# One attention layer's score products grouped by step, its value products moved to other banks, and its first projections moved across the batch boundary

## The chip, the cores and the metric

The kernel runs on one core of a Trainium2 chip. The metric is the device time of one execution in microseconds (us). The time before is 3672.24 us, the median of three executions (3670.72 to 3673.39). Differences under about 0.2% of it, 7 us, can't be told from no change.

## The reference, cut to what matters

Two attention layers follow each other on an image batch of 8 x 512 channels x 1024 positions. The change touches the first layer only:

```python
n = _group_norm(x, gn_w, gn_b)                      # 32 groups
qkv = jnp.einsum('dc,bchw->bdhw', qkv_w, n).reshape(B, 8, 3 * 64, H, W)
q, k, v = jnp.split(qkv, 3, axis=2)                 # 8 heads of 64
attn = jnp.einsum('bnchw,bncyx->bnhwyx', q, k) * scale
attn = softmax over the 1024 keys
o = jnp.einsum('bnhwyx,bncyx->bnchw', attn, v).reshape(B, C, H, W)
return jnp.einsum('dc,bchw->bdhw', out_w, o) + out_b[None, :, None, None] + x
```

The second layer is an attention with one head of 512 channels over the first one's result.

## The kernel before, in words

All five engines run programs of their own, written out in order by hand, and meet through semaphores. `over_batches` unrolls batch 0, loops over batches 1 to 6 and unrolls batch 7.

Every product is made of three matmuls of rounded parts (`three`): high by high, low by high, high by low. ScalarE (ACT) copies a result out of PSUM as its high part, and VectorE (DVE) then subtracts that from the result to get the low part.

In `attend_heads` (the first layer), a batch has 32 steps, named s. A step is 128 queries of a pair of heads; its two heads are e = 0 and 1. For each:

- `scores(s, e)` (L741, L742): six matmuls that contract over 64 rows only. The operand lies in rows 0 to 63 and 64 to 127, and each pair of matmuls uses one half for keys 0 to 511 and the other for keys 512 to 1023. The result fills one of the two halves of `slot`, a ring in PSUM (`Slots`) that scores, values (V), group statistics (GN) and output (OUT) share in a written order (`order`).
- `maxima` (DVE, L951), `exponentials` (ACT, L859), `inverses` (DVE, L957) and `normalise` (GpSimd, POOL, L1030) make probabilities of it.
- Two steps later (LAG), as item c = s - 2, `turn_item` (L755) transposes the probabilities in four parts a = 0 to 3 through two PSUM banks `turn`. `turn_his` (ACT, L867) and `turn_los` (DVE, L961) split them, and three parts later (BEHIND) `mix_item` (L771) multiplies them by the values into one half of a `mix` bank.
- `sides` (ACT, L877, L880), `add_sides` (POOL, L1036), `half_his` (ACT, L885) and `half_los` (POOL, L1040) gather the result; the last two once in four steps.

Into most steps one quarter of a Q or K projection is put (`project`, 12 matmuls into the other half of `mix`, split by `item_hi` and `item_lo`); `items_at` says which. The last two Q quarters of a pair stand in that pair's first two steps (LATER). The values are made in the first two steps (`project_v`, 24 matmuls of 512 columns into a `slot` half, four times) and the output at the end (`project_out`). The next batch's statistics, group norm and normalised tiles are spread over the steps: half a tile's statistics in every second step from 4 on, GN at 21 and 22, `norm.power` and `norm.coefficients` at 22, tiles at 25 to 28. SyncE issues all loads and stores in one order; among them are `load_vo`, which fetches the value weights for the next batch, one quarter after each finished output quarter, and `copy_q`.

Of the kernel before, what the change touches and what calls it, by code (L numbers as in the profile page):

```python
# [11 lines left out]
P = 128  # L12
# [8 lines left out]
HALF = 512  # L21
# [412 lines left out]
def attend_heads(nc, x, x1, scratch, vecs, ident, norm, n_hi, n_lo):  # L434

    with ExitStack() as ctx:
# [51 lines left out]
        proj_full, proj_hi, proj_read = sem("proj_full"), sem("proj_hi"), sem("proj_read")  # L488
        slot_full = sem("slot_full")
# [17 lines left out]
        AHEAD = (K, K + 1, K + 2, K + 3, Q, Q + 1)  # L507
        LATER = (Q + 2, LATE)
        PER_PAIR = (K, K + 1, Q, Q + 1, K + 2, K + 3) + LATER
        ITEMS = PAIRS * len(PER_PAIR)  # L510

        def items_at(s, last):

            g, t = s // JT, s % JT
            if g < PAIRS and t < 2:
                return [(g, LATER[t])]
            if g + 1 < PAIRS:
                return [(g + 1, PER_PAIR[t - 2])]
            if last or s < NEXT_AT:
                return []  # L520
            return [(PAIRS, AHEAD[s - NEXT_AT])]

        def item_number(b, g, n):

            if g == PAIRS:
                return item_number(b + 1, 0, n)
            return b * ITEMS + ((AHEAD + LATER) if g == 0 else PER_PAIR).index(n) + len(PER_PAIR) * g
# [16 lines left out]
        ring = Slots([], order(False), ("V", "S"), ("V", "GN", "OUT"))  # L544
# [6 lines left out]
        def half_of(h):  # L551

            return slice(h % 2 * HALF, (h % 2 + 1) * HALF)

# [20 lines left out]
        def _(sp):  # L575
# [29 lines left out]
            for n in (Q, Q + 1):  # L605
                copy_q(0, 0, n)

            def body(b, last):
# [30 lines left out]
                for g in range(PAIRS):  # L639
                    copy_q(b, g, Q + 2)  # L640
                    if g + 1 < PAIRS or not last:
                        q_next(g)
                    copy_q(b, g, LATE)
                    if g == 0:
                        sp.wait_ge(slot_full, r.full(b, ("V", JT // 2 - 1)))
# [22 lines left out]
                if not last:  # L668
                    k_turned(PAIRS)
                    k_next(PAIRS)  # L670
                    for n in (Q, Q + 1):
# [16 lines left out]
        def _(pe):  # L688
            def project(b, s, g, n):
# [4 lines left out]
                else:  # L694
                    wait(pe, mix_read, b * STEPS + max(0, s - 3))
                    pe.wait_ge(proj_read, number)
                if n in (K, K + 2):
# [14 lines left out]
            def body(b, last):  # L712
                r = ring_last if last else ring

                def project_v(i):

                    r.wait_free(pe, act_released, dve_released, b, ("V", i))
                    for kt in range(KT):
                        if i == 0:
                            pe.wait_ge(v_loaded[kt], b * 16 + 16)  # L720
                        for jj in range(2):
                            js = slice((2 * i + jj) * P, (2 * i + jj + 1) * P)
                            mm = three(nc, slot[:, r.slot(("V", i)), jj * HALF:(jj + 1) * HALF],
                                       n_hi[:, kt, js], n_lo[:, kt, js],
                                       w_vo[:, kt, 0, :], w_vo[:, kt, 1, :], kt == 0, kt == KT - 1)
                    mm.then_inc(slot_full, 1)
# [19 lines left out]
                def turn_item(c, a):  # L746
# [4 lines left out]
                    wait(pe, turn_lo, b * BANKS + (n - 1))  # L751
# [7 lines left out]
                def mix_item(n):  # L759
# [4 lines left out]
                    if n == 0:  # L764
                        pe.wait_ge(dve_released, r.dve_done(b, ("V", JT // 2 - 1)))
# [29 lines left out]
                for s in range(LAG):  # L795
                    scores(s, 0)
                    for g, n in items_at(s, last):
                        project(b, s, g, n)
                    scores(s, 1)
                    project_v(2 * s)  # L800
                    project_v(2 * s + 1)
                for s in range(LAG, STEPS + LAG):
                    c = s - LAG
                    for a in range(TURNS):
                        turn_item(c, a)
                        if TURNS * c + a >= BEHIND:
                            mix_item(TURNS * c + a - BEHIND)
                        if s == MEANS_AT and a == 2:
                            group_stats(s, norm.mean_matmul)
                        if s == VARS_AT and a == 2:  # L810
                            group_stats(s, norm.var_matmul)
                        if s < STEPS and a % 2 == 0:
                            scores(s, a // 2)
                        if a == 1:
                            for g, n in items_at(s, last):
                                project(b, s, g, n)
                for n in range(BANKS - BEHIND, BANKS):
                    mix_item(n)
                for g, n in items_at(STEPS + LAG, last):
                    project(b, STEPS + LAG, g, n)  # L820
# [10 lines left out]
        def _(act):  # L831
# [8 lines left out]
            def body(b, last):  # L840
                r = ring_last if last else ring

                def v_hi(i):
                    act.wait_ge(slot_full, r.full(b, ("V", i)))
                    for jj in range(2):
                        src = slot[:, r.slot(("V", i)), jj * HALF:(jj + 1) * HALF].rearrange("p (g e d) -> p g e d", g=PAIRS, e=2)
# [800 lines left out]
```

## Time and profile before

| | before |
|---|---|
| median of the runs | 3672.24 us |
| the profiled execution | 3666.43 us |
| its span | 3664.6 us |
| PE (TensorE matmul) busy | 3475.9 us, 95% |
| DVE busy | 2141.9 us, 58% |
| ACT busy | 1825.5 us, 50% |
| POOL busy | 994.6 us, 27% |
| mean granted TensorE clock | 0.982 |

The profile comes from one execution. The busy time of PE has modelled ends of pipelined matmuls, so that a busy PE isn't one that streams without a pause. Times in rows are counted from the start of the span. The first layer lies ahead of about 2540 us, the second behind it. A duration of an instruction contains some 0.09 us that the next one on its engine overlaps.

### The profile page before, as it was taken

To read this page: it belongs to the slowest core of one execution; us is meant where nothing else is said; L and a number is where in the kernel's file an instruction comes from. 1 tells how busy PE (TensorE), PEld (TensorE's weight loads), DVE (VectorE), ACT (ScalarE), POOL (GpSimd) and SP (SyncE) were. 2 spreads that over 40 slices of the span, in tenths; PEclk is the share of its full clock that TensorE was granted. 3 is DMA by queue.
4 is the path that set the end of the run, shared out by engine and by line. 5 is a ranking of instruction groups with operands and counts; after the bars stand their busy time and mean duration, and the time that the engine had idled before them with its cause. 6 is when DMAs were issued, how large, how long until landed. Compare 5 with 4: busy or idle time off the path is not lost. (4 is left out here: it accounts for less than half of the span.)

```text
span 3664.6 us, 66640 instructions
## 1 busy us (share of the span) xinstructions
PE 3475.9 (95%) x23680; PEld 2976.6 (81%) x23680; DVE 2141.9 (58%) x3559; ACT 1825.5 (50%) x3447; POOL 994.6 (27%) x852
## 2 busy tenths in 40 slices
PE   5999999999999899999999999989999999999999
PEld 3787787787788788778778778769898898988988
DVE  2487487487478568658748748753444434444442
ACT  2477377377477567657737737732121221212211
POOL 1235135144234324424414514511010111101100
PEclk8999999999999999999999999999999999999999
DMA  7321421422322322232142141121111211112101
GB/s 262 102 70 47 136 67 51 129 58 65 111 67 67 113 67 60 86 94 67 53 130 64 53 133 55 51 101 50 58 41 64 69 48 58 41 64 70 47 24 35
DMA packets 132882, 277.31 MB, mean 76 GB/s; under 512 B 19520, under 2 KB 85184, under 8 KB 130752
## 3 DMA queue, kind: packets, MB, share of 16 engines
q1 hardware_dynamic: 132544, 272.83, 23.7%
q8 instruction: 209, 3.42, 0.4%
q14 instruction: 129, 1.06, 0.1%
HBM read 193.09 MB, written 46.14 MB: 65 GB/s over the span
## 5 line engine op out<-in xcount | busy, mean ns | idle before, releaser
L1030 POOL TENSOR_SCALAR probs<-probs,inverse 128x1024 f32<-128x1024 f32 x512 | 574.4, 1122 | 1340.4 <-DVE inverse L957 1338.1
L859 ACT ACTIVATE probs<-slot,neg_max 128x1024 f32<-128x1024 f32 x512 | 570.4, 1114 | 404.5 <-DVE neg_max L951 404.5
L961 DVE TENSOR_TENSOR pt_lo<-turn,pt_hi 128x512 fp32r<-128x512 f32 x1024 | 700.8, 687 | 70.0 <-ACT pt_hi L867 56.1
L867 ACT ACTIVATE pt_hi<-turn 128x512 fp32r<-128x512 f32 x1024 | 609.8, 596 | 201.9 <-PE turn L755 199.7
L755 PE MATMUL turn<-tables,probs 128*128 128x128 f32 x4096 | 646.4, 280 | 38.2 <-DVE pt_lo L961 24.1
L755 PEld LDWEIGHTS turn<-tables,probs 128*128 128x128 f32 x4096 | 449.1, 140 | 234.5 <-issue 146.6
L951 DVE TENSOR_REDUCE neg_max<-slot 128x1 f32<-128x1024 f32 x512 | 624.4, 1220 | 25.2 <-PE slot L742 20.2
L771 PE MATMUL mix<-pt_hi,vt 128*128 128x256 f32 x2048 | 494.9, 323 | 13.0 <-DVE k_lo L928 10.4
L741 PE MATMUL slot<-k_hi,q_own 64*128 64x512 f32 x1024 | 453.4, 443 | 12.0 <-DVE probs L967 9.2
L742 PE MATMUL slot<-k_hi,q_other 64*128 64x512 f32 x1024 | 454.9, 444 | 0.0
L771 PE MATMUL mix<-pt_lo,vt 128*128 128x256 f32 x2048 | 409.8, 281 | 0.0
L1562 POOL TENSOR_SCALAR probs<-probs,inverse 128x1024 f32<-128x1024 f32 x64 | 71.8, 1122 | 964.4 <-DVE inverse L1474 964.4
L771 PEld LDWEIGHTS mix<-pt_hi,vt 128*128 128x128 f32 x2048 | 309.3, 191 | 18.3 <-DVE k_lo L928 10.4
L771 PEld LDWEIGHTS mix<-pt_lo,vt 128*128 128x128 f32 x2048 | 315.2, 189 | 0.0
L429 PE MATMUL mix<-pt_hi,v_hi 128*128 128x256 f32 x1024 | 297.3, 290 | 14.4 <-DVE y L1487 13.0
L429 PE MATMUL mix<-n_hi,w_qk 128*128 128x256 f32 x1024 | 295.9, 289 | 15.3 <-DMA w_qk<-w_split_dram 8.2
L430 PE MATMUL mix<-pt_lo,v_hi 128*128 128x256 f32 x1024 | 294.6, 288 | 0.0
L431 PE MATMUL mix<-pt_hi,v_lo 128*128 128x256 f32 x1024 | 294.4, 287 | 0.0
L431 PE MATMUL mix<-n_hi,w_qk 128*128 128x256 f32 x1024 | 292.2, 285 | 0.0
L430 PE MATMUL mix<-n_lo,w_qk 128*128 128x256 f32 x1024 | 291.8, 285 | 0.0
L741 PEld LDWEIGHTS slot<-k_hi,q_own 64*128 64x128 f32 x1024 | 188.2, 184 | 105.0 <-issue 21.0
L1367 ACT ACTIVATE pt_hi<-turn 128x512 fp32r<-128x512 f32 x128 | 76.4, 598 | 363.0 <-PE turn L1274 363.0
(139 smaller groups left out, 7257.4 us busy)
## 6 DMA issues: line engine op xcount, KB each, us to landing
x_in<-x SPq DMA_DIRECT2D x120, 512.0 KB, 4.2
w_qk<-w_split_dram SPq DMA_DIRECT2D x96, 512.0 KB, 3.7
w_vo<-w_split_dram SPq DMA_DIRECT2D x64, 512.0 KB, 4.9
q_other<-q_own SPq DMA_DIRECT2D x256, 128.0 KB, 2.4
probs<-x SPq DMA_DIRECT2D x32, 512.0 KB, 5.0
x<-probs SPq DMA_DIRECT2D x32, 512.0 KB, 6.1
y<-x SPq DMA_DIRECT2D x32, 512.0 KB, 4.3
out<-y SPq DMA_DIRECT2D x32, 512.0 KB, 3.0
```

What stands on the lines that cost most here:

```text
L429: nc.tensor.matmul(out, w_hi, m_hi, start=first, stop=False)
L430: nc.tensor.matmul(out, w_hi, m_lo, start=False, stop=False)
L431: return nc.tensor.matmul(out, w_lo, m_hi, start=False, stop=last)
L741: nc.tensor.matmul(first, q_own[own, part, qs], k[own, g % 2, 0:HALF], start=(n == 0), stop=(n == 2))
L742: mm = nc.tensor.matmul(second, q_other[other, part, qs], k[other, g % 2, HALF:N], start=(n == 0), stop=(n == 2))
L755: mm = nc.tensor.transpose(turn[:, a % 2, jj, t * P:(t + 1) * P], probs[:, tile_of(2 * (c // 2) + t, c % 2), j * P:(j + 1) * P], ident)
L771: mm = nc.tensor.matmul(mix[:, c % 2, 0:QU], vt[:, 2 * a + jj, h, :], part[:, a, jj, :], start=(k == 0 and a + jj == 0), stop=(k == 1 and ...
L859: nc.scalar.activation(probs[:, k, :], slot[:, r.slot(("S", i, e)), :], ACT.Exp, bias=neg_max[:, k:k + 1], accum_out=total[:, k:k + 1]).th ...
L867: nc.scalar.activation(pt_hi[:, a], turn[:, a % 2], ACT.Copy).then_inc(turn_hi, 1)
L951: nc.vector.tensor_reduce(neg_max[:, k:k + 1], slot[:, r.slot(("S", i, e)), :], AX_X, ALU.max, negate=True).then_inc(max_ready, 1)
L961: nc.vector.tensor_tensor(pt_lo[:, a], turn[:, a % 2], f(pt_hi[:, a]), ALU.subtract).then_inc(turn_lo, 1)
L1030: nc.gpsimd.tensor_scalar(probs[:, k, :], probs[:, k, :], inverse[:, k:k + 1], 1.0, ALU.mult, ALU.mult).then_inc(probs_ready, 1)
```

## The change

Three edits, all in the first layer:

1. In each step the 12 score matmuls of both heads stand in a row, ahead of the step's transposes. ACT, DVE and POOL are written in an order to suit. GN stands behind both scores of its step in the ring.
2. The values are made in eight pieces of one bank each. They go through the two banks of `turn` and the two of `mix`, not through `slot`, with semaphores of their own; they stand at the batch's start in the order V0 V1, both scores of step 0, V2 V3 V4, both scores of step 1, V5 V6 V7.
3. The last two Q quarters of the first pair, which stood in steps 0 and 1, are made at the end of the batch before, between parts of the output product. SyncE's `copy_q` and weight load for them stand there too, ahead of `load_vo`.

```diff
-        AHEAD = (K, K + 1, K + 2, K + 3, Q, Q + 1)
-        LATER = (Q + 2, LATE)
-        PER_PAIR = (K, K + 1, Q, Q + 1, K + 2, K + 3) + LATER
+        AHEAD = (K, K + 1, K + 2, K + 3, Q, Q + 1, Q + 2, LATE)
+        PER_PAIR = (K, K + 1, Q, Q + 1, K + 2, K + 3, Q + 2, LATE)
...
             if g < PAIRS and t < 2:
-                return [(g, LATER[t])]
+                return [(g, PER_PAIR[t - 2])] if g else []
...
                 items.append(("S", s, 0))
+                items.append(("S", s, 1))
                 if s in (MEANS_AT, VARS_AT):
                     items.append(("GN", s))
-                items.append(("S", s, 1))
-                if s < LAG:
-                    items += [("V", 2 * s), ("V", 2 * s + 1)]
...
+        def v_bank(v):
+
+            return mix[:, v % 2] if v % 4 >= 2 else turn[:, v % 2].rearrange("p a n -> p (a n)")
...
@@ sync, at the batch's end
-                    for n in (Q, Q + 1):
-                        copy_q(b, PAIRS, n)
+                    copy_q(b, PAIRS, Q)
                 for m in range(KT):
                     residual(m)
+                if not last:
+                    copy_q(b, PAIRS, Q + 1)
+                    copy_q(b, PAIRS, Q + 2)
+                    q_next(PAIRS)
+                    copy_q(b, PAIRS, LATE)
                 for m in range(KT):
                     if not last:
                         sp.wait_ge(slot_full, r.full(b, ("OUT", m)))
                         load_vo(m, W_V, v_loaded)
@@ tensor
-                for s in range(LAG):
-                    scores(s, 0)
+                project_v(0)
+                project_v(1)
+                scores(0, 0)
+                scores(0, 1)
+                project_v(2)
...
+                for s in range(LAG, STEPS + LAG):
+                    c = s - LAG
+                    if s < STEPS:
+                        scores(s, 0)
+                        scores(s, 1)
+                    turn_item(c, 0)
...
+                if not last:
+                    project(b, STEPS + LAG, PAIRS, Q + 1)
                 for m in range(2):
                     project_out(m, range(PAIRS - 1))
+                if not last:
+                    project(b, STEPS + LAG + 1, PAIRS, Q + 2)
                 for m in range(2):
                     project_out(m, [PAIRS - 1])
+                if not last:
+                    project(b, STEPS + LAG + 2, PAIRS, LATE)
                 for m in range(2, KT):
                     project_out(m, range(PAIRS))
@@ gpsimd
-                    if LAG < s <= STEPS:
-                        normalise(s - 1, 1)
-                    if s < STEPS:
+                    if s < LAG:
                         normalise(s, 0)
-                    if s < LAG:
+                        normalise(s, 1)
+                    if LAG <= s < STEPS:
+                        normalise(s, 0)
+                    if LAG <= s < STEPS:
                         normalise(s, 1)
                     if c >= 2 and c % 2 == 0:
                         add_sides(c // 2 - 1)
```

The order on DVE around the middle of a batch before, one step from one `maxima` of head 0 to the next (L951 maxima, L961 turn_los, L957 inverses, L928 item_lo):

```order
L951 TENSOR_REDUCE neg_max<-slot 128x1
L961 TENSOR_TENSOR pt_lo<-turn,pt_hi 128x512
L957 RECIPROCAL inverse<-total 128x1
L928 TENSOR_TENSOR k_lo<-mix,k_hi 128x256
L961 TENSOR_TENSOR pt_lo<-turn,pt_hi 128x512
L951 TENSOR_REDUCE neg_max<-slot 128x1
L961 TENSOR_TENSOR pt_lo<-turn,pt_hi 128x512 x2
```

and the same step now (L989 maxima, L999 turn_los, L995 inverses, L970 item_lo):

```order
L989 TENSOR_REDUCE neg_max<-slot 128x1
L999 TENSOR_TENSOR pt_lo<-turn,pt_hi 128x512
L989 TENSOR_REDUCE neg_max<-slot 128x1
L999 TENSOR_TENSOR pt_lo<-turn,pt_hi 128x512
L995 RECIPROCAL inverse<-total 128x1
L970 SCALAR_TENSOR_TENSOR q_own<-mix,q_own 128x256
L995 RECIPROCAL inverse<-total 128x1
L999 TENSOR_TENSOR pt_lo<-turn,pt_hi 128x512 x2
```

Head 1's maximum has moved ahead of the second split, and its inverse, which stood in the next step, ahead of the third and fourth.

On ACT in one of the steps with `half_his` before (L867 turn_his, L859 exponentials, L835 item_hi, L877 and L880 sides, L885 half_his), the step's end and the next one's start:

```order
L835 ACTIVATE k_hi<-mix 128x256
L867 ACTIVATE pt_hi<-turn 128x512
L877 ACTIVATE side<-mix 64x256
L880 ACTIVATE o_mid<-mix 64x256
L867 ACTIVATE pt_hi<-turn 128x512
L885 ACTIVATE o_hi<-o_mid 128x512
L867 ACTIVATE pt_hi<-turn 128x512
L859 ACTIVATE probs,total<-slot,neg_max 128x1024
```

and now (L900 turn_his, L892 exponentials, L870 item_hi, L910 and L913 sides, L918 half_his):

```order
L870 ACTIVATE k_hi<-mix 128x256
L900 ACTIVATE pt_hi<-turn 128x512
L892 ACTIVATE probs,total<-slot,neg_max 128x1024
L900 ACTIVATE pt_hi<-turn 128x512
L910 ACTIVATE side<-mix 64x256
L913 ACTIVATE o_mid<-mix 64x256
L918 ACTIVATE o_hi<-o_mid 128x512
L900 ACTIVATE pt_hi<-turn 128x512 x2
```

Head 1's exponential stands between the third and fourth splits of its own step, and the copies of `sides` behind the fourth, directly ahead of `half_his`.

## Rows read from the trace of the kernel before

**Rows 1.** Groups by line and form: busy us, mean ns, idle before, its releasers.

```profile
L429 PE MATMUL slot<-w_vo,n_hi 128*128 128x512 f32 x256 | 104.0, 406 | 25.0 <-ACT probs L859 25.0
L1036 POOL TENSOR_TENSOR o_mid<-o_mid,side 128x256 f32<-128x256 f32 x128 | 93.8, 733 | 85.7 <-ACT o_mid L880 74.8
```

**Rows 2.** Busy time by stage, batch 1, then batch 2's first three steps.

```profile
core 0: us, PE busy (x) PEld busy (x) DVE busy (x) ACT busy (x) POOL busy (x), PEclk, DMA share, GB/s
398.67:437.90 39.23, 36.46 (x197) 28.44 (x196) 17.20 (x27) 13.62 (x26) 5.61 (x5) 1.00 0.44 148
437.90:567.20 129.30, 129.30 (x1010) 109.81 (x1010) 107.07 (x176) 102.65 (x203) 52.10 (x49) 1.00 0.22 60
567.20:590.36 23.16, 22.49 (x174) 18.82 (x173) 17.54 (x37) 17.12 (x35) 9.73 (x9) 1.00 0.19 58
590.36:635.39 45.03, 40.20 (x301) 32.39 (x300) 36.05 (x56) 37.11 (x69) 26.33 (x20) 1.00 0.17 48
687.60:730.80 43.20, 38.05 (x196) 29.58 (x196) 16.00 (x26) 13.61 (x26) 5.60 (x5) 0.96 0.39 133
```

**Rows 3.** Timeline of PE, step 11 of batch 1: start, us, instruction.

```profile
499.67 0.49 PE L741 MATMUL slot<-k_hi,q_own 64*128 64x512 f32 x1
500.01 0.39 PE L741 MATMUL slot<-k_lo,q_own 64*128 64x512 f32 x1
...
500.24 0.39 PE L741 MATMUL slot<-k_hi,q_own 64*128 64x512 f32 x1
...
500.57 0.66 PE L755 MATMUL turn<-tables,probs 128*128 128x128 f32 x4
...
501.30 0.40 PE L771 MATMUL mix<-pt_lo,vt 128*128 128x256 f32 x2
501.54 0.60 PE L755 MATMUL turn<-tables,probs 128*128 128x128 f32 x4
501.90 0.48 PE L771 MATMUL mix<-pt_hi,vt 128*128 128x256 f32 x2
502.22 0.40 PE L771 MATMUL mix<-pt_lo,vt 128*128 128x256 f32 x2
502.55 0.50 PE L741 MATMUL slot<-k_hi,q_own 64*128 64x512 f32 x1
...
504.42 0.28 PE L429 MATMUL mix<-n_hi,w_qk 128*128 128x256 f32 x1
...
505.86 0.60 PE L755 MATMUL turn<-tables,probs 128*128 128x128 f32 x4
...
506.86 0.49 PE L741 MATMUL slot<-k_hi,q_own 64*128 64x512 f32 x1
```

**Rows 4.** The same step's timeline, other engines; idle before and releaser in brackets.

```profile
501.26 0.60 ACT L867 ACTIVATE pt_hi<-turn 128x512 fp32r<-128x512 f32 x1 [0.34 <-PE turn L755]
501.90 0.68 DVE L961 TENSOR_TENSOR pt_lo<-turn,pt_hi 128x512 fp32r<-128x512 f32 x1
504.00 1.23 DVE L951 TENSOR_REDUCE neg_max<-slot 128x1 f32<-128x1024 f32 x1
505.26 1.11 ACT L859 ACTIVATE probs<-slot,neg_max 128x1024 f32<-128x1024 f32 x1 [0.53 <-DVE neg_max L951]
506.50 0.16 DVE L957 RECIPROCAL inverse<-total 128x1 f32<-128x1 f32 x1 [0.67 <-ACT probs L859]
506.86 1.12 POOL L1030 TENSOR_SCALAR probs<-probs,inverse 128x1024 f32<-128x1024 f32 x1 [1.47 <-DVE inverse L957]
```

**Rows 5.** Batch 2's first values on PE; landing of four w_vo loads before them.

```profile
693.89 0.49 PE L429 MATMUL slot<-w_vo,n_hi 128*128 128x512 f32 x1 [2.81 <-ACT probs L859]
...
694.83 0.63 PE L429 MATMUL slot<-w_vo,n_hi 128*128 128x512 f32 x1
DMA to landing us min/median/max: 3.5/4.7/5.7
```

**Rows 6.** Timeline, POOL at step 22 of batch 1.

```profile
582.99 1.02 POOL L397 TENSOR_TENSOR norm_rstd<-norm_var_eps,tables 128x4 f32<-128x4 f32 x1
```

More of the change, by code:

```diff
@@ L604, in _ @@
             load_qk(K_SLOT, W_QK + 3)
-            for n in (Q, Q + 1):
+            for n in QS:
                 copy_q(0, 0, n)
+            sp.wait_ge(proj_full, item_number(0, 0, LATE) + 1)
+            load_qk(Q_SLOT, W_QK + 2)
             def body(b, last):
@@ L639, in body @@
                 for g in range(PAIRS):
[L640 to L643, printed above, removed]
+                    if g > 0:
+                        copy_q(b, g, Q + 2)
+                        if g + 1 < PAIRS or not last:
+                            q_next(g)
+                        copy_q(b, g, LATE)
                     if g == 0:
-                        sp.wait_ge(slot_full, r.full(b, ("V", JT // 2 - 1)))
+                        sp.wait_ge(v_full, b * JT + JT)
                         for c in range(4):
@@ L713, in body, with project_v @@
                 r = ring_last if last else ring
-                def project_v(i):
-                    r.wait_free(pe, act_released, dve_released, b, ("V", i))
+                def project_v(v):
+                    if v >= 4:
+                        pe.wait_ge(v_read, b * JT + (v - 3))
+                    elif v >= 2:
+                        wait(pe, mix_read, b * STEPS)
+                        pe.wait_ge(proj_read, b * ITEMS + len(AHEAD))
+                    elif v == 0:
+                        wait(pe, turn_lo, b * BANKS)
+                    js = slice(v * P, (v + 1) * P)
                     for kt in range(KT):
-                        if i == 0:
+                        if v == 0:
                             pe.wait_ge(v_loaded[kt], b * 16 + 16)
[L721 to L726, printed above, removed]
+                        mm = three(nc, v_bank(v), n_hi[:, kt, js], n_lo[:, kt, js],
+                                   w_vo[:, kt, 0, :], w_vo[:, kt, 1, :], kt == 0, kt == KT - 1)
+                    mm.then_inc(v_full, 1)
                 def scores(s, e):
@@ L798, in body @@
                         project(b, s, g, n)
[L799 to L816, printed above, removed]
+                    turn_item(c, 2)
@@ L915, in body @@
                 sides(STEPS - 1)
-                for g, n in items_at(STEPS + LAG, last):
-                    item_hi(b, STEPS + LAG, g, n)
+                if not last:
+                    item_hi(b, STEPS + LAG, PAIRS, Q + 1)
                 half_his(HALVES - 1)
+                if not last:
+                    item_hi(b, STEPS + LAG + 1, PAIRS, Q + 2)
+                    item_hi(b, STEPS + LAG + 2, PAIRS, LATE)
             over_batches(act, body)
@@ L1014, in body @@
                         norm.tile_mid(dve, b + 1, s - NORM_AT, x_in[:, (s - NORM_AT) % 2])
-                for g, n in items_at(STEPS + LAG, last):
-                    item_lo(b, STEPS + LAG, g, n)
-                for m in range(KT):
-                    residual(m)
+                if not last:
+                    item_lo(b, STEPS + LAG, PAIRS, Q + 1)
+                    item_lo(b, STEPS + LAG + 1, PAIRS, Q + 2)
+                residual(0)
+                residual(1)
+                if not last:
+                    item_lo(b, STEPS + LAG + 2, PAIRS, LATE)
+                residual(2)
+                residual(3)
             over_batches(dve, body)
```

140 lines of the change are left out of this document (86 added, 54 removed).

## The prediction

> **What bounds the kernel now.** I read the groups by line first: DVE, ACT and POOL have hundreds of us free, so PE is the suspect. The table of stages then cuts a batch into pieces [rows 2]. The reader is to see three kinds. Steps 3 to 20 (129.30 us, 7.18 each) show PE busy through the whole stretch. Steps 24 to 29 (45.03 us) show it busy for 40.20: in steps without a projection, and with the norm's tiles, DVE and ACT are late. The start (three steps) takes 39.23 us in batch 1 and 43.20 in batch 2, with PE idle for 3 to 5 us.
>
> The timeline of PE says what a busy step consists of [rows 3]. The three pairs of a 64-row block start at 499.67, 500.01 and 500.24: 0.34 for the first, 0.23 for the second, 0.33 until the transposes (500.57). Mixing to transposing takes 0.24 (501.30 to 501.54), transposing to mixing 0.36, first to second mix pair 0.32, and second pair to a score block 0.33 (502.22 to 502.55). A transpose and mix behind a block takes 0.97 (500.57 to 501.54), against 0.36 + 0.32 + 0.24 = 0.92. A block thus costs more than its three streamed pairs: 0.09 to enter, 0.11 in its first pair, 0.10 to leave, 0.05 behind, some 0.34 us.
>
> These pauses show a pipeline emptied at each switch between 64 and 128 rows. The Trainium skill (TensorEngine Tiling (Array Packing), Key Properties) says that a change of tiling mode drains the engine. It also says (TensorE: Matmul & The Clock Gate, "What overlaps and what doesn't") that a weight load overlaps running matmuls only if the row groups differ. By that rule the seam of the joined blocks, where rows 64 to 127 end one head and begin the next, would expose a load; my fourth case carries that.
>
> **Score blocks joined.** 12 matmuls in a row make one entry and one exit where there were two: 0.34 us off each step, 7.18 to 6.84 where PE sets the pace. 18 steps x 8 batches x 0.34 would be 49 us. But DVE, ACT and POOL now run in another order, so I lay one step out from the intervals of [rows 3, 4], with the first score matmul at 0. PE: transposes at 1.6, 2.55, 4.9 and 5.8, the projection from 3.5, next block at 6.84. From start to dependent start: transposes to turn_his 0.64 to 0.69 (500.57 to 501.26), turn_his to turn_los 0.64, maximum to exponential 1.26, exponential to inverse 1.24, inverse to normalise 0.36 [rows 4]. One behind another, an engine spends the duration less 0.09.
> - ACT: turn_his 2.3 and 3.2, exponential of head 0 at 3.7, item_hi 5.1, third turn_his 5.55, exponential of head 1 at 6.06, fourth turn_his 7.2, sides until 8.3.
> - DVE: the inverse of head 1 can't start before 7.3, and two turn_los stand behind it until 8.6, so the next step's maximum starts at 8.6 (1.8 in its own frame); second turn_los 4.6, item_lo 5.5. PE wants these for its fourth transposes (5.8) and the mix behind them (6.2, for which item_lo must have ended). It just fits, with 0.2 to spare, and the score block's wait on head 1's exponential (7.2 against 7.6) fits too. So plain steps get their 0.34.
> - Steps with half_his (6, 10, 14, 18 and three later): normalise of head 1 starts at 7.66 and add_sides (0.73) [rows 1] only behind it, so half_his starts at 9.7, not 8.3. turn_his, turn_los, maximum, turn_los follow a step later, all 1.06 late; PE waits 0.7. Four of these: +2.9.
> - Even steps with statistics: 0.55 to 0.75 more on DVE ahead of the maximum: 0.15 to 0.35 late on PE, five of these: +1.5.
> Steps 3 to 20: 18 x 6.84 + 2.9 + 1.5 = 127.5, against 129.3 [rows 2]: -1.8 per batch.
>
> **Group norm at steps 21 to 23.** GN now follows both scores in the ring, so the next scores' head 0 lands in the half of head 1 and waits for its exponential, and head 1 waits until DVE, behind its last turn_los, has read GN: 0.4 and 0.9 us, twice. At step 22 norm.power (1.02) [rows 6] stands on POOL behind head 1's normalise, add_sides and half_los, and DVE waits for it before it may take the maximum of step 23. From the block of step 22: normalise 8.5 to 9.6, add_sides 10.5, half_his, half_los 12.5, power 13.5, coefficients 14.0, then the chain maximum, turn_los, maximum, turn_los, item_lo, mix, next block at 18.7. Before, steps 21 to 23 took 23.16; now 7.25 + 18.7 = 25.95: +2.8 per batch.
>
> **Steps 24 to 31.** 24 and 25 take 6.84. Behind a norm tile (ACT 1.1, behind half_his and sides; DVE 0.7 behind that) the next maximum is 1.7 later than in a plain step; the loop block, turn_his, turn_los, maximum, turn_los, transposes, block then gives about 8.0, 9.5, 7.3 and 7.5 for 26 to 29. Sum 46.0 against 45.03: +1.0. Steps 30 and 31: one 0.34 won, one lost with half_his: 0.
>
> **Values and the start.** The four V items waited for `slot`: 25.0 us in all [rows 1], 2.81 in batch 2, and behind that wait V matmuls take 0.63 [rows 5] while the stage's mean granted clock is 0.96 [rows 2], that is, part of it at 1.2 GHz. V now waits for no exponential, and the late first maximum of the loop's batches lies under V0 and V1. The new start: 96 V matmuls at 0.23 (the interval of a 512-column pair) = 22.1, two joined blocks at 1.8 = 3.6, step 2 with fewer mixes, bound by turn_los: 6.5; sum 32.2. Before: 3 x 39.2 (batches 0, 1 and 7, outside the loop's jump back) + 5 x 43.2 = 333.6. After: 257.6.
> What comes back: two projections of 1.44 (504.42 to 505.86) [rows 3] per batch at its end, 8 x 2.88 = 23.0. There nothing else is late: item_lo and half_his lie under 36 output matmuls (8.2 us), the residuals under the LATE projection.
> And a new wait: V0 stands directly behind the last output quarter, at whose end SyncE issues the last quarter of the value weights. It lands 3.5 to 5.7 us after issue [rows 5], issued some 0.4 behind. V0 wants it 9 matmuls (2.1) after its start, and PE itself loses about 2 in the loop's jump. Stall: 5 x 1.5 + 2 x 2.5 = 12.6. SyncE's copy_q and weight load ahead of load_vo cost nothing: they end about 4 us after the LATE projection starts, and V0 needs the first quarter only 10 us later.
> Start and end: 333.6 - 257.6 - 23.0 - 12.6 = 40.4 us won.
>
> **Sum.** -40.4 + 8 x (-1.8 + 2.8 + 1.0) = -24 us. The profiled execution took 3666.4, 5.8 below the median of the runs (3672.2), so 3642 there and 3648 for the runs. Most comes from the start; the joined blocks win 49 us in the steps and lose them to the others' order.
>
> **Rivals.**
> 1. *The waits on POOL and DVE are hidden.* For it: in the table DVE and ACT are busy for 107 and 103 of 129.3 us, so there is room. Against it: the chains above are latencies, not loads. If half_his, statistics, GN and tiles cost no more than before: -40.4 - 8 x (6.1 + 0.7 + 0.7) = -100: 3572. Half of it 3610.
> 2. *DVE's order sets the pace of every step (slower).* Place: the inverse of head 1 ahead of two turn_los and the next maximum. The spare is 0.2 us at item_lo. From a chain 0.5 us longer than mine on, a step has lost its 0.34; if 0.9 longer, 20 steps x 8 lose another 0.4 beyond it, and the time is 3648 + 160 x 0.7 = 3760; at 0.6 longer, 3648 + 160 x 0.4 = 3712. For it: the chain has seven links of which each may carry 0.05 more. Against it: each link is an interval read from rows.
> 3. *The weights' wait lets the clock fall.* [rows 5] show matmuls at half clock behind an idle of 2.81. The new wait follows the jump's idle: some 9 matmuls at 0.2 more, 1.8 us, and landing at its maximum, 1.5 more: 7 x 3.3 = 23: 3671, no change.
> 4. *The seam is no seam.* If the first pair of the second head still shows 0.34, a step wins 0.23: in the 26 steps or so per batch that PE bounds, 0.11 x 26 x 8 = 23: 3671.
>
> **Chances.** Forecast 0.50, rival 1 0.17, rival 2 0.11, rival 3 0.11, rival 4 0.11. About 0.2% (7 us) is what a measurement can tell from no change. Faster by more (below 3665): the forecast 0.46, rival 1 0.17, 3 and 4 together 0.11: 0.74. Same: 0.04 + 0.10 = 0.14. Slower: rival 2 and a little of 3: 0.12. The forecast's own range is 3630 to 3665; with half of rival 1 and with rivals 3 and 4, 3600 to 3678.
>
> **What would show it.** Joined blocks with starts 0.34, then 0.23 five times. Steps 3 to 20 in about 127.5 us with releasers "ACT pt_hi" and "DVE pt_lo" ahead of transposes in steps 7, 11, 15 and 19; POOL's norm_rstd about 13 us behind step 22's block; V0's fourth quarter released by the w_vo DMA. Wrong would be: PE busy through steps 3 to 20 in 123 us (rival 1), every step with a PE gap ended by k_lo or pt_lo (rival 2), V matmuls of 0.63 in each batch (rival 3), or a first pair of 0.34 at the seam (rival 4).

## The result, and the profile after

The changed kernel takes 3718.24 us (median of four, 3717.25 to 3722.73); the kernel before took 3671.48 beside it. The ratio is 1.0138, 95% interval 1.0123 to 1.0153: 47 us slower, where the prediction had 3648 and a range that ended at 3678. The prediction was wrong in its sign.

The span grew by 51.8 us. The page of the changed kernel, its first lines and the line of the granted clock:

```profile
span 3716.4 us, 66349 instructions
PE 3467.7 (93%) x23680; PEld 3021.9 (81%) x23680; DVE 2068.9 (56%) x3559; ACT 1845.2 (50%) x3447; POOL 992.1 (27%) x852
...
PEclk8999999999999999999999999989999999999999
```

PE's busy time is 8 us less, yet the span is longer: PE stands idle more. Which of its instructions it idles ahead of is told by the costliest groups. Of the changed kernel (busy us, mean ns, then idle before and its releaser):

```profile
L773 PE MATMUL turn<-tables,probs 128*128 128x128 f32 x4096 | 652.8, 283 | 114.8 <-DVE pt_lo L999 113.5
...
L892 ACT ACTIVATE probs<-slot,neg_max 128x1024 f32<-128x1024 f32 x512 | 569.7, 1113 | 157.5 <-PE turn L773 85.0
```

And the same two of the kernel before:

```profile
L859 ACT ACTIVATE probs<-slot,neg_max 128x1024 f32<-128x1024 f32 x512 | 570.4, 1114 | 404.5 <-DVE neg_max L951 404.5
...
L755 PE MATMUL turn<-tables,probs 128*128 128x128 f32 x4096 | 646.4, 280 | 38.2 <-DVE pt_lo L961 24.1
```

PE now waits 114.8 us ahead of transposes, where it waited 38.2. And the exponential has a new releaser. Before, it waited only for its maximum; now 85.0 us of its wait end with PE's transposes.

The table of stages says where. Batch 2 of the changed kernel: values to the block of step 3, then steps 3 to 20, 21 to 23, 24 to 29, from step 30 to the output, the output (same columns as [rows 2]):

```profile
714.10:740.50 26.40, 25.56 (x143) 20.16 (x142) 13.92 (x23) 12.83 (x24) 5.41 (x5) 1.00 0.21 77
740.50:868.70 128.20, 126.28 (x1010) 110.03 (x1009) 100.04 (x173) 101.84 (x199) 51.34 (x49) 1.00 0.21 60
868.70:895.70 27.00, 22.69 (x173) 19.56 (x173) 17.25 (x36) 17.52 (x35) 10.48 (x11) 0.96 0.20 59
895.70:945.40 49.70, 42.09 (x303) 35.60 (x302) 34.34 (x55) 37.93 (x69) 26.28 (x20) 0.92 0.15 44
945.40:976.80 31.40, 29.27 (x226) 26.99 (x226) 18.36 (x31) 21.49 (x44) 8.74 (x9) 0.95 0.20 53
976.80:1003.80 27.00, 24.86 (x122) 20.71 (x121) 6.38 (x7) 1.67 (x4) 1.62 (x2) 1.00 0.68 217
```

(The first stretch leaves out the first values, some 7 us.) Against [rows 2], 3 to 20 went from 129.30 to 128.20, 21 to 23 from 23.16 to 27.00, 24 to 29 from 45.03 to 49.70. And the granted clock: 0.96, 0.92 and 0.95 in the last three of these stretches of the steps, where the kernel before has 1.00. By the trace's record of the granted clock, the core spent 247.9 us at 1.2 GHz in 50 spells, before 135.7 us in 26. Of these, 119.5 us lie between the block of step 3 and the first output matmul of a batch, where the kernel before had none.

All eight batches together, in us. "Start and end" is the time until the first batch's start, the stretches from each start to the block of step 3, and from each first output matmul to the next batch. The last three columns are runs of the next section.

| stage | before | forecast | after | values only | half late | four edits |
|---|---|---|---|---|---|---|
| start and end | 644.7 | 604.3 | 609.1 | 609.8 | 612.0 | 613.7 |
| steps 3 to 20 | 1034.4 | 1020 | 1027.1 | 1034.4 | 1010.8 | 999.5 |
| steps 21 to 23 | 185.1 | 207.5 | 215.3 | 185.2 | 193.3 | 184.7 |
| steps 24 to 29 | 359.1 | 367 | 402.9 | 359.1 | 385.6 | 353.8 |
| step 30 | 56.6 | 56.6 | 56.1 | 56.6 | 56.3 | 55.9 |
| step 31 to the output | 162.7 | 162.7 | 186.3 | 162.8 | 174.7 | 169.4 |

The first rows came near. Steps 24 to 29 and the stretch behind step 31 cost 67.4 us together where 8 were forecast.

**The joined block is as forecast.** PE, step 11 of batch 1, one row of each pair:

```profile
500.19 0.50 PE L756 MATMUL slot<-k_hi,q_own 64*128 64x512 f32 x1
500.53 0.39 PE L756 MATMUL slot<-k_lo,q_own 64*128 64x512 f32 x1
500.76 0.39 PE L756 MATMUL slot<-k_hi,q_own 64*128 64x512 f32 x1
...
501.23 0.39 PE L757 MATMUL slot<-k_lo,q_other 64*128 64x512 f32 x1
501.46 0.39 PE L757 MATMUL slot<-k_hi,q_other 64*128 64x512 f32 x1
501.78 0.66 PE L773 MATMUL turn<-tables,probs 128*128 128x128 f32 x4
```

0.34, then 0.23 also across the seam, then 0.32 into the transposes. But step 10, just ahead of it, shows the block broken in two:

```profile
492.12 0.66 PE L773 MATMUL turn<-tables,probs 128*128 128x128 f32 x4
493.18 0.50 PE L756 MATMUL slot<-k_hi,q_own 64*128 64x512 f32 x1
...
493.75 0.39 PE L756 MATMUL slot<-k_hi,q_own 64*128 64x512 f32 x1
494.07 0.49 PE L756 MATMUL slot<-k_hi,q_own 64*128 64x512 f32 x1
494.40 0.39 PE L756 MATMUL slot<-k_lo,q_own 64*128 64x512 f32 x1
```

The second head starts 0.32 behind the third pair and pays 0.33 once more. It waited for `slot`, and that for an exponential on ACT:

```profile
491.65 0.60 ACT L900 ACTIVATE pt_hi<-turn 128x512 fp32r<-128x512 f32 x1
492.81 1.12 ACT L892 ACTIVATE probs<-slot,neg_max 128x1024 f32<-128x1024 f32 x1 [0.57 <-PE turn L773]
```

Head 1's exponential could have started at 492.24 and waited until the fourth transposes (492.12 + 0.66) were through. `exponentials` writes into one of six tiles of probabilities (KEPT), and in odd steps the tile's last reader is the fourth transposes of the same step. This wait stands in the kernel's text and not in my layout.

**Where the half output meets a norm tile.** Steps 26 and 27 of batch 1. PE, then ACT, POOL and DVE:

```profile
620.50 1.11 PE L773 MATMUL turn<-tables,probs 128*128 128x128 f32 x4 [2.05 <-DVE pt_lo L999]
621.27 0.78 PE L789 MATMUL mix<-pt_hi,vt 128*128 128x256 f32 x2
...
630.02 0.66 PE L773 MATMUL turn<-tables,probs 128*128 128x128 f32 x4 [2.35 <-DVE pt_lo L999]
...
624.85 0.74 POOL L1087 TENSOR_TENSOR o_mid<-o_mid,side 128x256 f32<-128x256 f32 x1
...
625.62 0.63 ACT L918 ACTIVATE o_hi<-o_mid 128x512 fp32r<-128x512 f32 x1 [0.85 <-POOL o_mid L1087]
626.16 1.23 ACT L413 ACTIVATE n_hi<-x_in,norm_b,norm_a 128x1024 fp32r<-128x1024 f32 x1
...
627.43 0.81 DVE L419 TENSOR_SCALAR x_in<-x_in,norm_a,norm_b 128x1024 f32<-128x1024 f32 x1 [2.66 <-ACT n_hi L413]
628.15 1.22 DVE L989 TENSOR_REDUCE neg_max<-slot 128x1 f32<-128x1024 f32 x1
```

Read from the bottom up: the maximum of step 27 starts at 628.15, because DVE waited 2.66 us for the tile's high part; ACT wrote that behind `half_his`, which waited for POOL's sum. PE waits 2.35 us in the end. The transposes of 620.50 take 1.11 instead of 0.66 and the mixes 0.78 instead of 0.48: the clock is at its lower level.

### The profile page after: what moved, and what is told of

It is laid out like the page before. It is cut to its first block and busy times, and to the rows that moved or that the text cites. A ratio compares the mean times of both kernels' runs of the same rounds, so it can differ in the third digit from the quotient of the medians.

```text
span 3716.4 us, 66349 instructions
## 1 busy us (share of the span) xinstructions
PE 3467.7 (93%) x23680; PEld 3021.9 (81%) x23680; DVE 2068.9 (56%) x3559; ACT 1845.2 (50%) x3447; POOL 992.1 (27%) x852
## 5 line engine op out<-in xcount | busy, mean ns | idle before, releaser
L773 PE MATMUL turn<-tables,probs 128*128 128x128 f32 x4096 | 652.8, 283 | 114.8 <-DVE pt_lo L999 113.5
L999 DVE TENSOR_TENSOR pt_lo<-turn,pt_hi 128x512 fp32r<-128x512 f32 x1024 | 681.3, 684 | 71.0 <-ACT pt_hi L900 70.8
L900 ACT ACTIVATE pt_hi<-turn 128x512 fp32r<-128x512 f32 x1024 | 605.1, 598 | 216.1 <-PE turn L773 202.5
L773 PEld LDWEIGHTS turn<-tables,probs 128*128 128x128 f32 x4096 | 465.7, 143 | 237.8 <-DVE pt_lo L999 197.4
L892 ACT ACTIVATE probs<-slot,neg_max 128x1024 f32<-128x1024 f32 x512 | 569.7, 1113 | 157.5 <-PE turn L773 85.0
L989 DVE TENSOR_REDUCE neg_max<-slot 128x1 f32<-128x1024 f32 x512 | 620.2, 1214 | 0.0
L789 PE MATMUL mix<-pt_hi,vt 128*128 128x256 f32 x2048 | 506.6, 329 | 0.0
L756 PE MATMUL slot<-k_hi,q_own 64*128 64x512 f32 x1024 | 424.2, 443 | 16.2 <-ACT probs L892 7.9
L757 PE MATMUL slot<-k_hi,q_other 64*128 64x512 f32 x1024 | 423.4, 443 | 0.0
L789 PEld LDWEIGHTS mix<-pt_lo,vt 128*128 128x128 f32 x2048 | 324.7, 195 | 0.0
L789 PEld LDWEIGHTS mix<-pt_hi,vt 128*128 128x128 f32 x2048 | 319.5, 197 | 2.2 <-DVE pt_lo L999 1.5
L429 PE MATMUL mix<-pt_hi,v_hi 128*128 128x256 f32 x1024 | 296.6, 290 | 14.4 <-DVE y L1539 13.0
L756 PEld LDWEIGHTS slot<-k_hi,q_own 64*128 64x128 f32 x1024 | 197.1, 192 | 118.3 <-ACT probs L892 44.1
L995 DVE RECIPROCAL inverse<-total 128x1 f32<-128x1 f32 x512 | 81.2, 159 | 350.7 <-ACT probs L892 349.3
```

The source lines that it names most:

```text
L429: nc.tensor.matmul(out, w_hi, m_hi, start=first, stop=False)
L756: nc.tensor.matmul(first, q_own[own, part, qs], k[own, g % 2, 0:HALF], start=(n == 0), stop=(n == 2))
L757: mm = nc.tensor.matmul(second, q_other[other, part, qs], k[other, g % 2, HALF:N], start=(n == 0), stop=(n == 2))
L773: mm = nc.tensor.transpose(turn[:, a % 2, jj, t * P:(t + 1) * P], probs[:, tile_of(2 * (c // 2) + t, c % 2), j * P:(j + 1) * P], ident)
L789: mm = nc.tensor.matmul(mix[:, c % 2, 0:QU], vt[:, 2 * a + jj, h, :], part[:, a, jj, :], start=(k == 0 and a + jj == 0), stop=(k == 1 and ...
L892: nc.scalar.activation(probs[:, k, :], slot[:, r.slot(("S", i, e)), :], ACT.Exp, bias=neg_max[:, k:k + 1], accum_out=total[:, k:k + 1]).th ...
```

## The experiments

Twelve kernels ran, each beside the kernel before. Single edits are made to the changed kernel unless it says otherwise.

**1. The parts apart.** "Values only" has edits 2 and 3 of the change, with the steps written as before; "steps only" is the kernel before with the joined blocks and the orders that go with them:

```diff
 (values only: in every step from 2 on)
-                    if s < STEPS:
-                        scores(s, 0)
-                        scores(s, 1)
...
+                        if s < STEPS and a % 2 == 0:
+                            scores(s, a // 2)
```

> The changed kernel with its steps 2 to 33 in the old order on all engines (the two heads' score blocks apart, GN between them); values in the banks of turn and mix and the first projections at the batch's end stay. Theory 1, the joined blocks and their order cost everything: the two trace stages of start and batch boundary are worth -36 us by my comparison of the traces (S0 to S3 -56, output to next batch +18, first start +3), steps as before, so about 3630 to 3638. Rival, the new start and the projections at the end carry part of the loss (an idle ahead of V0 lets the clock fall): 3670 or more.

> The kernel before with only its steps 2 to 33 in the new order (score blocks joined, GN behind both, orders of ACT, DVE and POOL); values and projections as before. Theory 1: steps 3 to 20 win 7, steps 21 to 23 lose 30, 24 to 29 lose 44, 31 to the output lose some 14 to 24: +80 to +90, 3745 to 3765. Rival, the loss comes only from joined steps and new batch boundary together: under 3720.

Values only: 3634.57, ratio 0.992 (0.9904 to 0.9937). Steps only: 3747.62, 1.0225 (1.02 to 1.0249). The moved values and projections win 32 us (3634.57 beside 3667.03), and the table has them in the start (644.7 to 609.8); the joined steps lose 81 us (3747.62 beside 3667.03). The two add up to the 47 us of the whole change. Behind step 31, steps only takes 186.0 us, as the changed kernel does: that loss belongs to the steps and not to the moved projections. Batch 2 of values only, steps 3 to 20 and 24 to 29:

```profile
717.50:846.80 129.30, 129.30 (x1011) 109.80 (x1010) 107.03 (x175) 102.73 (x203) 52.30 (x49) 1.00 0.21 60
...
869.90:915.00 45.10, 40.28 (x303) 32.41 (x302) 36.09 (x56) 37.19 (x69) 26.32 (x20) 1.00 0.16 48
```

**2. A seventh tile of probabilities.**

```diff
-        KEPT = 6
+        KEPT = 7
...
-        o_lo = sb("o_lo", [P, PAIRS, N], F32R)
+        o_lo = sb("o_lo", [P, PAIRS - 1, N], F32R)
...
-                    if i >= 3:
+                    if 2 * i + e >= KEPT:
+                        was = 2 * i + e - KEPT
```

> The changed kernel with seven tiles of probabilities in place of six, so that head 1's exponential in odd steps no longer waits for its own step's fourth transposes. To make room, the low part of the fourth pair's output isn't kept: its high part is multiplied in its place, with the same number and shape of instructions. Theory 2, this wait (which my prediction's layout of a step left out) is late by 0.6 to 0.8 us in odd steps and holds inverse and two turn_los behind it: plain steps 6.83 in place of 7.03, seams whole in all steps, the wait of 1.65 us ahead of step 32's transposes gone; 7 us per batch, 3655 to 3670. Rival, the order on DVE alone (inverse ahead of two turn_los) makes them: at most 10 us off, 3705 to 3718.

This kernel leaves out the low part of the fourth pair's output, so that its results are less exact; it serves for the time alone. It takes 3663.97, ratio 0.9987 (0.9976 to 0.9999). 54 us come back. ACT's exponential no longer waits for PE at all, but for its maximum:

```profile
L893 ACT ACTIVATE probs<-slot,neg_max 128x1024 f32<-128x1024 f32 x512 | 571.0, 1115 | 71.0 <-DVE neg_max L990 71.0
```

The even ones of steps 4 to 20 take 6.83, where the changed kernel takes 7.03. The odd ones, whose maximum stands behind half a tile's statistics, stay at 7.00 and 7.07, and at 7.50 with `half_his`. Steps 3 to 20 come to 1012.9 in eight batches and the stretch behind step 31 to 170.7; 21 to 23 (209.4) and 24 to 29 (385.9) stay long. The wait that I left out is real, and it isn't all.

**3. Extra work ahead of the waits.** Twelve matmuls whose result nobody reads, once in steps 26, 27, 28 and 32 (`filled`), once in 26 and 28 alone (`fill_two`, shown):

```diff
+                    if s in (26, 28):
+                        fill(s)
                     turn_item(c, 2)
```

> The changed kernel with 60 matmuls more per batch that compute nothing needed: 12 of 256 columns (1.44 us at the full clock) into the idle half of a mix bank in each of steps 26, 27 and 28 ahead of the third transposes, and 12 ahead of step 32's first transposes, where PE waits for 1.6 to 2.1 us. Theory 3, behind each of these waits the granted clock is at half for 3.4 us and costs 1.7 us of matmul time: the fill lies inside the waits, two to three of four falls per batch go, and the kernel is faster with more work: 3680 to 3695. Rival, the waits alone cost and the clock doesn't matter: 3715 to 3725, since the fill removes no wait.

> The changed kernel with 12 more matmuls of 256 columns in steps 26 and 28, whose results nobody reads, ahead of the third transposes where TensorE waits 2.05 us. Theory A (behind such a wait the clock falls to 1.2 GHz, and this adds to the wait's own price): steps 26 and 28 get shorter by 0.8 us each although they hold 1.4 us more work, steps 24 to 29 take 48.0 us per batch where they took 49.7, and the time at half clock falls by 50 us over the kernel; in all 3705 to 3712, if the longer loop costs nothing at the batch's start. Theory B (the clock is no price of its own): steps 26 and 28 stay at 9.5 us or grow, 3716 to 3735.

The four fills: 3754.1 (1.0242, 1.0224 to 1.0259), far from either theory. The fill of step 32 waited 2.1 us itself for `sides`, and the start and end took 23 us more, so the whole time says nothing on the clock. Its steps 26 to 28 do: only 6.8 us of them are at half clock, in eight batches, where the changed kernel has 58.0, and steps 24 to 29 take 395.1 for 402.9, though they hold 288 more matmuls.

The two fills: 3710.31 (1.0111, 1.0091 to 1.0131), 8 us under the changed kernel with 192 more matmuls; the two intervals overlap, so the gain itself isn't shown. In batch 2, steps 26 and 28 take 8.69 and 8.30 us where they took 9.51 and 9.52. But step 27 now has a wait of 2.86 and the fall of the clock, 10.13 against 8.67, and the time at half clock falls by 37 us, not 50.

The price of a fall is to be had from one kernel, that of experiment 6, in which the same wait comes with and without it. Step 26 of batch 2, then of batch 3:

```profile
899.22 0.66 PE L773 MATMUL turn<-tables,probs 128*128 128x128 f32 x4 [2.06 <-DVE pt_lo L999]
900.95 0.66 PE L773 MATMUL turn<-tables,probs 128*128 128x128 f32 x4 [0.59 <-DVE pt_lo L999]
...
1187.17 0.66 PE L773 MATMUL turn<-tables,probs 128*128 128x128 f32 x4 [2.05 <-DVE pt_lo L999]
1188.90 1.11 PE L773 MATMUL turn<-tables,probs 128*128 128x128 f32 x4 [0.60 <-DVE pt_lo L999]
```

In batch 2 the clock stays full and the step takes 8.68; in batch 3 it is at half for 3.4 us and the step takes 9.52, as in the changed kernel (9.51). In its own step such a spell thus costs 0.83. But the next step gives it back: step 27 takes 8.49 behind the full clock and 7.34 behind the fall, and its first wait is 1.30 us behind the one and 0.33 behind the other. That the other engines catch up during the longer step 26 fits this, and wasn't tested. The long step 27 of the two fills is of the same kind. The kernel of experiment 4 has no fill; where its clock stays full in step 26 (batch 2), its steps 26 and 27 take 8.67 and 10.13, with a wait of 2.87, the times of the two fills. The changed kernel has 112 us more at half clock than before, as much as 33 spells of 3.4 us. At 0.83 each that is 27 us, an estimate that leaves out what the next step gives back.

**4. The coefficients one step later.** The maximum of step 23 stands behind them, and they wait for the power on POOL:

```diff
-        STATS_AT, MEANS_AT, VARS_AT, COEF_AT, NORM_AT, NEXT_AT = 4, 21, 22, 22, 25, 29
+        STATS_AT, MEANS_AT, VARS_AT, COEF_AT, NORM_AT, NEXT_AT = 4, 21, 22, 23, 25, 29
```

> The changed kernel with one edit: the norm's coefficients on VectorE stand at the end of step 23, not of step 22, so that the maximum of step 23 no longer waits behind them for the power on GpSimd. Theory A (the written order around the power makes step 22 long: its 11.2 us hold two waits of 1.7 and 0.6 us and the clock falls behind them): steps 21 to 23 take 23.5 us per batch where they took 27.0, in all 3690 (3683 to 3697). Theory B (the ring's order, with group statistics behind both scores, is what costs there): the waits of 0.70 and 0.52 us stay, steps 21 to 23 stay within 1 us of 27.0 and the time at 3710 to 3722.

3693.48, ratio 1.0063 (1.0046 to 1.008): theory A. Steps 21 to 23 took 215.3 us in all and take 187.5. The changed kernel's power and what waited for it:

```profile
591.95 1.01 POOL L397 TENSOR_TENSOR norm_rstd<-norm_var_eps,tables 128x4 f32<-128x4 f32 x1
...
593.00 0.16 DVE L405 TENSOR_TENSOR norm_a<-norm_rstd,vecs 128x4 f32<-128x4 f32 x1 [3.77 <-POOL norm_rstd L397]
```

**5. The norm's tiles inside their steps.** On DVE (on ACT and POOL likewise):

```diff
                         item_lo(b, s, g, n)
+                    if NORM_AT <= s < NORM_AT + KT:
+                        norm.tile_mid(dve, b + 1, s - NORM_AT, x_in[:, (s - NORM_AT) % 2])
                     if s < STEPS:
                         inverses(s, 1)
```

> The changed kernel with the norm's tiles moved inside their steps: on ScalarE the high part behind head 0's exponential, on VectorE the middle part ahead of head 1's inverse, on GpSimd the low part behind head 0's normalisation; all three stood at the step's end. Theory A (a tile at the end of the order holds up the next step's maximum, and this chain makes steps 26 to 28 long): they go from 9.5, 8.7 and 9.5 us to about 7, steps 24 to 29 from 49.7 to about 43.5 per batch, in all 3670 (3660 to 3680). Theory B (these steps hold too little TensorE work for the work of the other engines, in whatever order): 24 to 29 stay at 48 us or more, 3705 or more.

3684.81, ratio 1.0038 (1.0026 to 1.005), a little outside the range. In batch 2, steps 26 and 28 take 7.37 and 7.39, near theory A's 7 (28 takes 6.5 in most other batches); step 27, behind `half_his`, took 10.78 with a wait of 3.18, so that 24 to 29 take 46.5 per batch and not 43.5. The tiles' place is a cause, the half output is another.

**6. The half output a step later.** On ACT, and POOL's low part at the next step's start:

```diff
                     turn_his(c, 1)
+                    if c >= 5 and c % 4 == 1:
+                        half_his(c // 4 - 1)
                     if s < STEPS:
                         exponentials(s, 0)
...
-                    if c >= 4 and c % 4 == 0:
-                        half_his(c // 4 - 1)
```

> The changed kernel with the high part of a head's half output moved on ScalarE behind the next step's second transposed part, and its low part on GpSimd to the next step's start. Theory A (ScalarE waits there for GpSimd's sum, and the transposed parts behind it come late): the waits of 0.46 us in steps 7, 11, 15 and 19 go, steps 3 to 20 take 126.4 us per batch where they took 128.3, step 27 and the stretch from step 31 to the output a little less: 3718 - 8 x 3.5 = 3690 (3680 to 3702). Theory B (the wait only moves: head 0's exponential now stands behind it): 3712 to 3725.

3654.38, ratio 0.9958 (0.9941 to 0.9974): 64 us better, more than twice what theory A had, and faster than before. Batch 2, steps 3 to 20, 21 to 23, 24 to 29:

```profile
729.10:855.30 126.20, 126.09 (x1009) 110.05 (x1008) 99.67 (x173) 101.96 (x199) 51.47 (x49) 1.00 0.21 61
855.30:879.50 24.20, 21.68 (x175) 18.83 (x174) 17.25 (x36) 17.01 (x35) 10.27 (x11) 1.00 0.16 35
879.50:926.90 47.40, 40.16 (x301) 33.87 (x300) 34.01 (x55) 38.59 (x69) 26.54 (x21) 0.96 0.20 61
```

I had counted its 0.46 in four steps. It also stood in step 22, where the power and step 23 were behind it (step 23 takes 8.35, not 11.20), and in 26 and 30.

**7. Head 1's inverse behind the third split.**

```diff
-                    if s < STEPS:
-                        inverses(s, 1)
                     turn_los(c, 2)
+                    if s < STEPS:
+                        inverses(s, 1)
                     turn_los(c, 3)
```

> The changed kernel with one instruction of VectorE moved: head 1's inverse stands behind the third turn_los of its step, where it stood ahead of it. VectorE idles for 1.3 to 1.75 us there, so that the split fits into the idle time, and the next step's maximum comes 0.6 us earlier wherever it is the late one. Theory A (the inverse ahead of two splits holds up the next step, rival 2 of the prediction): the waits of 0.46 us in five steps a batch go, steps 23, 26, 27 and 28 get shorter by 0.6 us or more each, the stretch behind step 31 by 1, 6 us a batch in all: 3670 (3655 to 3685). Theory B (only the orders on ScalarE and GpSimd are late, as the run with the late half output has them): under 2 us a batch, 3702 to 3718.

3691.89, ratio 1.0078 (1.006 to 1.0096): 26 us, half of theory A. The odd steps with statistics and no `half_his` go from 7.07 to 6.87, the even ones stay at 7.03. The waits of 0.46 stay too: there DVE waits for ACT's split, and ACT, at `half_his`, for POOL's sum.

**8. The edits together.** Those of 4, 5 and 6; and all four:

> The changed kernel with the coefficients at step 23, the norm's tiles inside their steps and the half output's parts a step later. Theory A (the three are late in places of their own, apart from step 23 and steps 26 and 28, in which two of them meet): 64 us from the half output, some 7 more from the coefficients and 25 from the tiles: 3622 (3612 to 3632), under the kernel with only the values and projections moved (3635), and so the joined blocks bring something. Theory B (what one edit wins another loses, as with the wait that moved from step 26 to step 27): 3635 to 3655.

> The same three edits, and head 1's inverse on VectorE behind the third turn_los. Theory A (in step 32 and in the even steps head 1's inverse is still late): another 1 to 2 us a batch, 3610 (3600 to 3620). Theory B (with the other three edits nothing waits for it any more): the same as with the three alone, within 5 us.

3622.7 (0.9879, 0.9864 to 0.9894) and 3602.43 (0.9827, 0.9813 to 0.9841). Theory A both times. The second version beats the kernel before (3664.49 beside it) by 1.7%. Its page and group of the transposes, and batch 2's steps 3 to 20 and 24 to 29:

```profile
span 3600.6 us, 66349 instructions
...
L773 PE MATMUL turn<-tables,probs 128*128 128x128 f32 x4096 | 634.3, 278 | 30.9 <-DVE pt_lo L999 27.5
```

```profile
710.40:835.20 124.80, 124.80 (x1011) 110.17 (x1010) 103.64 (x173) 102.04 (x199) 51.58 (x49) 1.00 0.21 62
...
858.20:903.30 45.10, 40.65 (x303) 33.95 (x302) 35.92 (x59) 37.43 (x69) 26.39 (x21) 0.96 0.21 67
```

PE is busy through steps 3 to 20 again, now in 124.80 us, and its idle time ahead of transposes is 30.9 where it was 114.8.

**9. The same care without the joined blocks.** "Values only" with the edits of 5 and 6:

> The kernel with the score blocks apart, and with the values and first projections moved, plus the two edits that can be made there as well: the half output's parts a step later, the norm's tiles inside their steps. Theory A (with its blocks apart TensorE is busy in the plain steps, and only steps 26 to 29 have waits for these edits to take): steps 3 to 20 stay at 129.3 us per batch, 24 to 29 go from 44.9 to about 43, in all 3620 to 3635, so that the lead of the version with the joined blocks and four edits (3602) comes from the joined blocks. Theory B (the edits are worth as much with the blocks apart): 3605 or less, and the joined blocks bring nothing.

3647.9, ratio 0.9947 (0.9934 to 0.9961). Neither theory: 13 us slower than values only, though the two intervals just touch. With the blocks apart, PE was busy in the plain steps, and `half_his` ahead of an exponential adds 0.28 to each step that holds it (7.46 for 7.18); steps 26 to 28 get waits of 1.7 to 2.0 us of their own. In eight batches, 3 to 20 take 8.3 us more than in values only, 24 to 29 take 10.3 more and 21 to 23 take 8.9 less. So of these two orders each wins in the joined steps (64 and 33 us), and together they win nothing in the others. The lead of the four edits (32 us over values only) is the size of the gain in steps 3 to 20, 1034.4 - 999.5 = 35 us, where PE was already busy throughout with the blocks apart, so it comes with the joined blocks. The edits of 4 and 7 weren't tried with the blocks apart.

## Why the prediction was wrong

- **What bounds the kernel; the joined block**: right. 0.34 and five times 0.23, so the fourth rival is out. By the rule that it named (the Trainium skill, TensorE: Matmul & The Clock Gate, "What overlaps and what doesn't") a load would be exposed at the seam. The trace does not agree: 0.23 across the seam, as inside the block.
- **Start and end**: right within 5 us (-35.6 for -40.4). The batch's values from V0 to step 3 take 33.5 us (706.92 to 740.4) where 32.2 + 1.5 were forecast. The weights' wait is there: 0.94 to 2.97 us in seven batches, 12.2 in all, for a forecast 12.6 (whose terms add up to 12.5). In batch 2:

```profile
708.87 0.40 PE L431 MATMUL turn<-w_vo,n_lo 128*128 128x512 f32 x1
710.43 0.50 PE L429 MATMUL turn<-w_vo,n_hi 128*128 128x512 f32 x1 [1.17 <-DMA w_vo<-w_split_dram]
```

- **Steps 3 to 20**: -7.3 us for -14.4. The layout had head 1's exponential at 6.06 right behind the third turn_his, with nothing else to wait for. That is the step of the prediction that failed: in odd steps the exponential waits for the fourth transposes of its own step, to get its output tile. The even steps behind these take 7.03 where I had 6.84 (6.83 with seven tiles), 14.2 us in all (1027.1 less 1012.9). PE's wait with `half_his` was 0.46 where I had 0.7, which hid about half of that. The odd steps with statistics take 0.16 to 0.23 more than 6.84, inside the forecast 0.15 to 0.35 (step 25, which has none, takes 6.83). With the one missing wait gone, the kernel takes 3664, inside the range (3600 to 3678): it explains 54 of the 70 us by which the prediction missed.
- **Steps 21 to 23**: +30.1 us for +22.4. The mechanism was right: the power starts 12.25 us behind step 22's block (591.95 less 579.70) for 12.5 forecast. The size lacked the late exponential (209.4 us with seven tiles for 215.3) and the clock, which falls behind step 23's waits of 1.7 and 0.6 us.
- **Steps 24 to 29**: +43.8 us for +8. This is the term that turned the sign. The chain (half output, tile, maximum) was named, but I gave it 8.0, 9.5, 7.3 and 7.5 us for steps 26 to 29; the trace has 9.51, 8.67, 9.52 and 7.73 in batch 2. Steps 26 to 28 have no projection to cover a delay. With seven tiles they and step 29 take 8.26, 10.14, 7.21 and 8.10 in batch 3, much nearer to the forecast, so that step 28's 9.52 for 7.3 was the late exponential, with the fall of the clock behind its wait. That is 17 us of the 43.8 in eight batches. The rest is the chain itself, which the late half output (17 us alone) and the tiles inside their steps (31 us alone) shorten; how much of it goes through the clock is open.
- **Step 31 to the output**: +23.6 us for 0. I weighed only item_lo and half_los against the output matmuls and not step 32's transposes, which stand behind the late head 1 of step 31:

```profile
666.45 0.66 PE L773 MATMUL turn<-tables,probs 128*128 128x128 f32 x4 [1.65 <-DVE pt_lo L999]
```

With seven tiles the stretch is 16 us shorter, so most of this is the same missing wait.

Summed: -35.6 - 7.3 + 30.1 + 43.8 - 0.4 + 23.6 = +54, against a span that grew by 51.8; the second layer makes up the rest. Of the rivals, the second (DVE's order) had the right sign and a time near the result, but as a loss in every step, which the runs don't show: moving the inverse brings 26 us, moving the half output, which I counted at 2.9 us a batch, brings 64. The third was right in that the clock counts, and mostly wrong on where: 119.5 us at half clock lie behind waits in steps 23 to 32. At the weights the clock fell in three batches of seven, with waits of 2.88, 2.13 and 2.97 us, and not in the four with 0.94 to 1.17. Batch 6:

```profile
1899.40 0.50 PE L429 MATMUL turn<-w_vo,n_hi 128*128 128x512 f32 x1 [2.13 <-DMA w_vo<-w_split_dram]
...
1900.86 0.63 PE L431 MATMUL turn<-w_vo,n_lo 128*128 128x512 f32 x1
```

What isn't settled: the effects don't add up (64, 33, 26 and 25 us alone, 116 together), and how much of each goes through the clock was only estimated.

## What to carry to other kernels

When work is reordered across engines, lay out every wait of each instruction, the one for its output buffer too: a buffer that was long free can have its last reader in the same step afterwards. Then look for the step with the least cover (here those without a projection, and the first behind the last block), since a delay that a full step absorbs comes through there. And a regrouping that is good for the bound engine may only pay once the orders of the others are written anew: the same change made the kernel 47 us slower with its first order and 62 us faster (3602.4 beside 3664.5) with four small moves.

## What the runs showed of the hardware

- A fall of the clock to 1.2 GHz can follow waits of 1.65 to 2.35 us inside otherwise busy steps. The wait alone doesn't decide it: in one kernel, step 26 has waits of 2.06 and 0.59 us in batch 2 and keeps its clock, and of 2.05 and 0.60 in batch 3 and loses it. In steps 3 to 32 of the changed kernel the spells last 3.4 or 6.8 us.
- A spell of 3.4 us made its own step 0.83 us longer (9.51 for 8.68), and the next one 1.15 us shorter (7.34 for 8.49 in the kernel of experiment 6).
- Work that nobody needs, put ahead of such waits in steps 26 to 28, kept the clock up there (6.8 us at half for 58.0). Over the whole kernel it brought 8 us or less in one placing and, with more of it, cost 36 us in another.
